# Graph attention with two score operands: the own row's leaky rectifier split into a linear score product and a plain rectified copy

## The chip, the cores and the metric

The kernel runs on one core of a Trainium2 chip. The metric is the device time of one execution in microseconds; before the change it is 4514.4 us, the median of three runs (4511.78 to 4515.8). The profiled execution took 4519.67 us, of which 4517.9 us lie between its first and its last instruction (the span).

## The reference, cut to what matters

Four graph networks run one after the other over 50,000 nodes of 128 features and 25,000 edges; each ends in a residual sum and a layer norm. The change concerns the second, three layers of an attention network (its slope is 0.2, `x` is the layer's input):

```python
for l in range(W_src.shape[0]):
    xs = x @ W_src[l]
    xd = x @ W_dst[l]
    h = jax.nn.leaky_relu(xs[src] + xd[dst], negative_slope=NEG_SLOPE)
    e = h @ att[l]
    m = jax.ops.segment_max(e, dst, num_segments=N)
    a = jnp.exp(e - m[dst])
    s = jax.ops.segment_sum(a, dst, num_segments=N)
    alpha = a / (s[dst] + 1e-16)
    out = jax.ops.segment_sum(alpha[:, None] * xs[src], dst, num_segments=N) + bias[l]
    x = jax.nn.relu(out)
```

Every node also has an edge to itself. The kernel subtracts the score of that own edge from the scores of all edges of its node, so that the own edge counts as zero: it needs e(edge) - e(own), with e(own) = att . leaky(x[dst] @ (W_src + W_dst)). Edges come sorted by destination.

## The kernel before

Edges are cut into 49 chunks of 512 (`ECH`), each four tiles of 128. The stretches of the program are: a set-up that derives weights and flags; dense layers over all nodes on four engines, while POOL scatters and gathers the index map; then eight layers over the edges: `first`, `gat2_0`, `gat2_1`, `gat2_2`, `mean`, `gat4_0`, `gat4_1`, `heads`. Between two of them all engines meet (`end_phase`). The change concerns the set-up and the three `gat2` layers.

Each `gat2` layer keeps the state of every destination in SBUF (`state`, features by edge slots). In the order of one chunk, with the engine that does it:

- `ga` (POOL): four indirect DMAs gather 128 source rows each into one of a ring of buffers, 13 or 14 deep (`COUNT`, kind `G`). A gather waits until `ct` of the chunk that used the buffer has read it.
- `sp` (VectorE, L1112): a scan that spreads each destination's state over its edges, in place in `state`.
- `sf` (TensorE, L1534): the spread state times `gB` = `gS` + `gD`, the own row before its rectifier, into bank 1. `eb` (ScalarE, L1581) copies it to a buffer of kind B, `lb` (VectorE, L1649) applies the leaky rectifier there: max(0.2 x, x).
- `pr` (TensorE, L1539 and L444): the spread state times `gD` plus the gathered row, transposed, into bank 0. `ea` (ScalarE, L1585) copies it to a buffer of kind A, `la` (VectorE, L1649) is its leaky rectifier.
- `sc` (TensorE, L1475): for each term four products of 128 rows by 32 columns. The pad `attp` holds the attention vector in one column, `nattp` its negative, so that the two terms add att . leaky(A) - att . leaky(B) into the chunk's row of bank 2. L1649 is the line of both rectifiers.
- For a group of 8 chunks (5 or 4 at the ends, seven groups in all) the softmax chain follows: `ev`, `m1`, `mrow`, `m2`, `mcol`, `m3`, `ex`, `s1`, `srow`, `s2`, `scol`, `s3`, `fin`, `fo`. The `m` and `s` steps are VectorE's (`m1` and `s1` open with L1400 and L1434), `mrow` to `fin` are TensorE's, `ev`, `ex` and `fo` (L1363, L1368, L1380) are ScalarE's. `fo` brings the weights.
- With the weights of its group, a chunk is combined: `ld` (a load of the own rows by SyncE), `mh` and `mg` (ScalarE, L1596, scale rows by weights), `ct` (TensorE, L444, transposes and adds), `cs` (VectorE, L1628, a scan over the destination's edges), `rl` (ScalarE, L1604, bias and rectifier), `rw` (TensorE, L450, product with the next layer's weights), `re` (ScalarE, L1607), `st` (SyncE stores rows), `ps` (VectorE, L1633, puts the result into `state`).
- `gat2_0` also transposes the spread state and stores it (`ot`, `oe`, `os`); `gat2_2` has no `rw` but a residual and a layer norm (`rt`, `y`, `bs`, `bv`, `sd`, `rs`, `no`, `xt`, `xe`, where `y` is L1659 and `no` L1141).

The order on each engine is written by hand: `ORDER` gives for each layer a period per chunk, a start of the combine steps behind the score steps, and for each step an engine and an offset; `turns_of` sorts the steps of each engine by (chunk times period + offset). The numbers set nothing but this order. Each engine goes through its list strictly in order, and each step waits for the counts of the steps that it needs. The last chunks of a layer follow a second list with a period of their own, the tail.

## Time and profile before

| | value |
|---|---|
| median of 3 runs | 4514.4 us |
| profiled execution / its span | 4519.67 us / 4517.9 us |
| TensorE busy | 3713.5 us (82%) |
| VectorE busy | 3504.0 us (78%) |
| ScalarE busy | 2774.0 us (61%) |
| POOL busy | 2564.7 us (57%) |
| both rectifiers, L1649, 294 times | 196.6 us, 673 ns each |
| mean granted TensorE clock | 0.912 of 2.4 GHz |

PE is TensorE's product, PEld its weight load, DVE VectorE, ACT ScalarE, SP SyncE. Busy time is what an engine spent on instructions; a share of it over the whole span is an average over stages with different limits, so a stage has to be read alone. fp32 products show as two instructions each (x8 for four). A row of the timeline gives start, duration, engine, line, instruction, what it writes and reads, and in brackets the idle time ahead of it with what ended it; `L429` and `L435` are waits of a queue. "issue" is idle time in which the engine waited for nothing that the profile shows.

### The profile page before, as it was taken

To read this page: it belongs to the slowest core of one execution; us is meant where nothing else is said; L and a number is where in the kernel's file an instruction comes from. 1 tells how busy PE (TensorE), PEld (TensorE's weight loads), DVE (VectorE), ACT (ScalarE), POOL (GpSimd) and SP (SyncE) were. 2 spreads that over 40 slices of the span, in tenths; PEclk is the share of its full clock that TensorE was granted. 3 is DMA by queue.
4 is the path that set the end of the run, shared out by engine and by line. 5 is a ranking of instruction groups with operands and counts; after the bars stand their busy time and mean duration, and the time that the engine had idled before them with its cause. 6 is when DMAs were issued, how large, how long until landed. Compare 5 with 4: busy or idle time off the path is not lost. (4 is left out here: it accounts for less than half of the span.)

```text
span 4517.9 us, 90945 instructions
## 1 busy us (share of the span) xinstructions
PE 3713.5 (82%) x28779; PEld 3013.3 (67%) x28779; DVE 3504.0 (78%) x10891; ACT 2774.0 (61%) x6709; POOL 2564.7 (57%) x2460
## 2 busy tenths in 40 slices
PE   4999999999997998897897787588677567588886
PEld 3989988898895665565465454477566455477776
DVE  6988888888895554786786689577688688688887
ACT  2766666666674664687577589777434233276776
POOL 3777777777200002773773656077676477367764
PEclk9999999999999999998998889699899688688998
DMA  3554477777543333564344245333466244312221
GB/s 99 165 153 164 159 232 247 234 251 246 192 153 105 111 108 93 145 170 133 82 134 125 78 134 147 95 94 98 109 165 168 82 124 129 87 54 66 66 62 47
DMA packets 669815, 599.40 MB, mean 133 GB/s; under 512 B 75978, under 2 KB 531101, under 8 KB 669284
## 3 DMA queue, kind: packets, MB, share of 16 engines
q1 hardware_dynamic: 586228, 442.35, 31.1%
q0 software_dynamic: 83184, 152.34, 13.0%
q8 instruction: 172, 2.82, 0.3%
q14 instruction: 231, 1.89, 0.1%
HBM read 262.59 MB, written 334.60 MB: 132 GB/s over the span
## 5 line engine op out<-in xcount | busy, mean ns | idle before, releaser
L1101 POOL DMA_INDIRECT work<-table,grow x1176 | 1307.1, 1111 | 1362.4 <-SPq L429 918.4
L439 PE MATMUL bank<-ident,work 128*128 128x128 f32 x6664 | 1021.0, 289 | 297.8 <-DMA work<-table,grow 80.2
L439 PEld LDWEIGHTS bank<-ident,work 128*128 128x128 f32 x6664 | 802.6, 149 | 435.2 <-issue 131.8
L963 ACT ACTIVATE work<-bank 128x512 f32<-128x512 f32 x882 | 516.0, 596 | 313.3 <-PE bank L450 195.7
L444 PEld LDWEIGHTS bank<-ident,work 128*128 128x128 f32 x2548 | 331.4, 156 | 286.7 <-issue 242.7
L450 PE MATMUL bank<-gS,work 128*128 128x128 f32 x3528 | 502.3, 287 | 12.1 <-ACT work L1604 6.1
L444 PE MATMUL bank<-ident,work 128*128 128x128 f32 x2548 | 397.4, 301 | 122.2 <-issue 99.8
L450 PEld LDWEIGHTS bank<-gS,work 128*128 128x128 f32 x3528 | 446.2, 198 | 61.9 <-issue 36.0
L845 POOL DMA_INDIRECT work<-in_x,work x392 | 381.7, 974 | 122.3 <-issue 111.2
L1112 DVE TENSOR_TENSOR_SCAN work<-same,work 128x512 f32<-128x512 uint8 x343 | 433.7, 1264 | 5.3 <-SPq L429 4.1
L1628 DVE TENSOR_TENSOR_SCAN work<-same,work,bank 128x512 f32<-128x512 uint8 x258 | 328.6, 1274 | 89.8 <-PE bank L444 48.7
L1022 DVE TENSOR_SCALAR work<-work,mv,rs 128x128 f32<-128x128 f32 x1176 | 329.7, 359 | 48.4 <-issue 48.1
L450 PE MATMUL bank<-V,work 128*128 128x128 f32 x2352 | 331.9, 285 | 12.1 <-ACT work L1821 7.5
L450 PEld LDWEIGHTS bank<-V,work 128*128 128x128 f32 x2352 | 294.1, 196 | 32.8 <-ACT work L961 16.5
L1946 ACT ACTIVATE work<-work,alc 128x128 f32<-128x128 f32 x784 | 244.9, 390 | 80.7 <-PE bank L439 79.6
L1649 DVE SCALAR_TENSOR_TENSOR work<-work 128x512 f32<-128x512 f32 x294 | 196.6, 673 | 115.1 <-ACT work L1585 113.2
L1881 POOL DMA_INDIRECT out<-work,first_row x196 | 201.4, 1027 | 139.5 <-ACT work L1141 83.3
L1101 POOL DMA_INDIRECT work<-table,mean_w x196 | 204.5, 1043 | 124.4 <-SPq L429 64.9
L828 POOL DMA_INDIRECT node_row<-work x196 | 197.6, 1008 | 121.0 <-issue 63.5
L1004 DVE BATCH_NORM_STATS2 st<-work 128x6 f32<-128x128 f32 x1176 | 248.7, 273 | 0.2
L1141 ACT ACTIVATE work<-work,neg_mean,rs 128x128 f32<-128x128 f32 x588 | 240.8, 483 | 12.4 <-DVE neg_mean L1131 12.0
L1539 PE MATMUL bank<-work,gD 128*128 128x512 f32 x294 | 181.5, 702 | 55.4 <-DMA work<-table,grow 55.2
(317 smaller groups left out, 7810.7 us busy)
## 6 DMA issues: line engine op xcount, KB each, us to landing
table<-work SPq DMA_DIRECT2D x931, 256.0 KB, 2.3
work<-table SPq DMA_DIRECT2D x245, 256.0 KB
work<-own SPq DMA_DIRECT2D x147, 256.0 KB, 2.9
work<-in_x SPq DMA_DIRECT2D x98, 256.0 KB, 3.7
out<-work SPq DMA_DIRECT2D x98, 256.0 KB
own<-work SPq DMA_DIRECT2D x98, 256.0 KB
work<-table,grow POOLq DMA_INDIRECT x1176
staged<-work POOLq DMA_DIRECT2D x49, 256.0 KB
```

The costliest lines, as they stand in the source:

```text
L439: ins = nc.tensor.transpose(dst[:, j * P:(j + 1) * P], src[:, j * P:(j + 1) * P], ident[:, :])
L444: ins = nc.tensor.matmul(dst[:, j * P:(j + 1) * P], src[:, j * P:(j + 1) * P], ident[:, :], start=first and j == 0, stop=last and j == TIL ...
L450: ins = nc.tensor.matmul(dst[:, j * P:(j + 1) * P], src[:, j * P:(j + 1) * P], mat[:, :], start=True, stop=True)
L845: pool.indirect_dma_start(rows(xring[n])[:, j, :], None, a["x"], bass.IndirectOffsetOnAxis(ap=cols[:, t:t + 1], axis=0)).then_inc(s_xg[n], 16)
L963: ins = nc.scalar.activation(d[buf][l], bank[l][:, :], ACT.Copy)
L1004: ins = v.bn_stats(st[:, l, j, :], of[:, j * P:(j + 1) * P])
L1022: ins = v.tensor_scalar(to[:, j * P:(j + 1) * P], of[:, j * P:(j + 1) * P], mv[:, l, j, 0:1], rs[:, l, j:j + 1], ALU.subtract, ALU.mult)
L1101: pool.indirect_dma_start(rows(into)[:, j, :], None, table[number][0:TAB + EP if layer == "heads" else TAB, :], bass.IndirectOffsetOnAxis( ...
L1112: nc.vector.tensor_tensor_scan(piece, same_as_before(layer, i), piece, start, ALU.mult, ALU.add).then_inc(S["sp"].sem, 1)
L1141: ins = nc.scalar.activation(to[:, j * P:(j + 1) * P], src[:, j * P:(j + 1) * P], ACT.Identity, bias=neg_mean[:, n, j:j + 1], scale=rs[:, ...
L1628: v.tensor_tensor_scan(along(layer, into), same_as_before(layer, i), along(layer, bank[4 + i % 2][:, :]), start, ALU.mult, ALU.add).then_i ...
L1946: ins = nc.scalar.activation(to[:, j * P:(j + 1) * P], b[:, j * P:(j + 1) * P], ACT.Copy, scale=col)
```

## The change

With r(x) = max(x, 0), the leaky rectifier is leaky(x) = 0.2 x + 0.8 r(x), so the own row's score is 0.2 att . own + 0.8 att . r(own), and att . own = (gB att) . state is a linear function of the spread state, whose vector `lin` = gB att can be worked out once. The change has these parts:

- `eb` becomes a rectifier (`ACT.Relu`) out of bank 1 in place of a copy; `lb` is gone, and `sc` waits for `eb` in its place.
- `nattp` holds -0.8 att in place of -att; a third term of `sc` multiplies the spread state by the pad `srcp` with -0.2 `lin`.
- The set-up transposes the three `gB` (TensorE), copies them to `turned_b` and multiplies them with `att` into three columns, which VectorE copies to `lin0` to `lin2`. Each layer fills `srcp` at its start.
- The order table of `gat2_0` has other numbers; that of the other two loses `lb`, and the tail of `gat2_2` is moved as a whole by 3.

Cut to its core (the waits, names and the table's first line of `gat2_0`):

```diff
@@ -198,29 +198,29 @@
     "gat2_0": (64, 352,
-        "ga:pool:99 sp:dve:-47 sf:pe:27 eb:act:85 lb:dve:96 pr:pe:70 ea:act:120 la:dve:115 sc:pe:132 ot:pe:35 oe:act:86 "
+        "ga:pool:240 sp:dve:-116 sf:pe:25 eb:act:75 pr:pe:72 ea:act:123 la:dve:107 sc:pe:120 ot:pe:37 oe:act:75 "
...
@@ -320,7 +321,7 @@
             mats[f"q{h}"] = q_all[:, h * P:(h + 1) * P]
-        c = {nm: sb("c_" + nm, [P, 1]) for nm in "bm b1 bz gb0 gb1 gb2 att0 att1 att2 vb1 vb2".split()}
+        c = {nm: sb("c_" + nm, [P, 1]) for nm in "bm b1 bz gb0 gb1 gb2 lin0 lin1 lin2 att0 att1 att2 vb1 vb2".split()}
         bc = {"gb2": mats["gb2_rows"]}
@@ -368,7 +369,7 @@
         for text, layers, per in (
-                ("sp", LAYERS[1:], ECH), ("pr ea sc", SOFT, ECH), ("sf eb la lb", GAT2, ECH),
+                ("sp", LAYERS[1:], ECH), ("pr ea sc", SOFT, ECH), ("sf eb la", GAT2, ECH),
                 ("mg", GAT2 + ["mean"] + GAT4, ECH), ("mh", GAT2 + GAT4, ECH), ("ct cs", GAT2 + ["mean"] + GAT4, ECH),
@@ -468,6 +469,7 @@
         turned = work[:, 7 * P:16 * P]
+        turned_b = work[:, 12000:12000 + 3 * P]
         tcol = work[:, 16 * P:16 * P + NT]
@@ -554,7 +556,7 @@
         V_SET = "clear lines heads cont ends q0b asd q0e gB q1b V3m q1e turned tot lin".split()
-        P_SET = "heads rrow q0r turn q0c q1r q1c lin tr".split()
+        P_SET = "heads rrow q0r turn q0c turn_b q1r q1c lin tr".split()
 
@@ -710,6 +712,8 @@
             link(v.tensor_tensor(mats["Wxi"][:, :], turned[:, P:2 * P], ident[:, :], ALU.add))
+            pe_done(dve, "turn_b")
+            link(v.tensor_copy(turned_b, bank[2][:, P:4 * P]))
             reached("turned")
@@ -719,6 +723,8 @@
             link(v.tensor_tensor(mats["Wz"][:, :], b3[:, 0:P], mats["W1a"][:, :], ALU.add))
+            for l in range(3):
+                link(v.tensor_copy(c[f"lin{l}"][:, :], b3[:, P + 64 + l:P + 65 + l]))
             link(v.tensor_tensor(c["bz"][:, :], b3[:, P:P + 1], c["b1"][:, :], ALU.add))
@@ -779,6 +785,10 @@
             to_columns("q0c")
+            set_done(pe, "gB")
+            for l in range(3):
+                last = t.transpose(bank[2][:, (1 + l) * P:(2 + l) * P], mats[f"gB{l}"][:, :], ident[:, :])
+            reached(last, "turn_b")
             set_done(pe, "q1b")
@@ -793,6 +803,8 @@
                 t.matmul(b3[:, P + 8 * k:P + 8 * k + 8], T_(2 + k), comb[k], start=True, stop=True)
+            for l in range(3):
+                t.matmul(b3[:, P + 64 + l:P + 65 + l], turned_b[:, l * P:(l + 1) * P], c[f"att{l}"][:, :], start=True, stop=True)
             for h in range(HEADS):
@@ -1540,11 +1552,11 @@
                     pe.wait_ge(S["la"].sem, S["la"].done(layer, i))
-                    pe.wait_ge(S["lb"].sem, S["lb"].done(layer, i))
+                    pe.wait_ge(S["eb"].sem, S["eb"].done(layer, i))
                     q, _ = turn_of(layer, i)
                         chain_wait(pe, layer, q - 1, "ev")
-                    ins = score(pe, layer, i, ((attp, buf(layer, "A", i)), (nattp, buf(layer, "B", i))), bank[2])
+                    ins = score(pe, layer, i, ((attp, buf(layer, "A", i)), (nattp, buf(layer, "B", i)), (srcp, part(layer, i))), bank[2])
                 elif name == "ot":
@@ -1578,7 +1590,7 @@
                     act.wait_ge(S["sc"].sem, S["sc"].done(layer, i - COUNT[layer]["B"]))
-                    ins = nc.scalar.activation(buf(layer, "B", i), bank[1][:, :], ACT.Copy)
+                    ins = nc.scalar.activation(buf(layer, "B", i), bank[1][:, :], ACT.Relu)
                 elif name == "ea":
@@ -1636,17 +1648,18 @@
             link(dve, v.tensor_copy(attp[:, PADC:PADC + 1], c[f"att{k}"][:, :]))
-            link(dve, v.tensor_scalar(nattp[:, PADC:PADC + 1], c[f"att{k}"][:, :], -1.0, None, ALU.mult))
+            link(dve, v.tensor_scalar(nattp[:, PADC:PADC + 1], c[f"att{k}"][:, :], SLOPE - 1.0, None, ALU.mult))
+            link(dve, v.tensor_scalar(srcp[:, PADC:PADC + 1], c[f"lin{k}"][:, :], -SLOPE, None, ALU.mult))
 
                     spread(dve, layer, i)
-                elif name in ("la", "lb"):
-                    dve.wait_ge(S["e" + name[1]].sem, S["e" + name[1]].done(layer, i))
-                    b = buf(layer, name[1].upper(), i)
-                    v.scalar_tensor_tensor(b, b, SLOPE, b, ALU.mult, ALU.max).then_inc(S[name].sem, 1)
+                elif name == "la":
+                    dve.wait_ge(S["ea"].sem, S["ea"].done(layer, i))
+                    b = buf(layer, "A", i)
+                    v.scalar_tensor_tensor(b, b, SLOPE, b, ALU.mult, ALU.max).then_inc(S["la"].sem, 1)
                 elif name == "cs":
```

The rows below give an instruction's place, its line, kind, and what it writes and reads. In the changed kernel lines lie 12 or 13 higher behind the set-up: L1662 is the old L1649, L1640 the old L1628, L1645 the old L1633, L1124 the old L1112, L1412 and L1446 the old L1400 and L1434, L1487 the old L1475, L1416 and L1438 the old L1404 and L1426.

VectorE in `gat2_0`, where one group's `m1` follows a spread; before:

```order
1225 L1112 SCALAR_TENSOR_TENSOR work<-same,work 128x512
1226 L1400 SCALAR_TENSOR_TENSOR seg<-cc,seg 128x129
1227 L1401 SCALAR_TENSOR_TENSOR seg<-cc,seg 128x129
1228 L1649 SCALAR_TENSOR_TENSOR work<-work 128x512
1229 L1404 SCALAR_TENSOR_TENSOR seg<-frow,bank 1x128
1230 L1405 SCALAR_TENSOR_TENSOR seg<-brow,bank 1x128
1231 L1406 COPY erow<-seg 1x32x4
1232 L1407 COPY erow<-seg 1x32x4
1233 L1649 SCALAR_TENSOR_TENSOR work<-work 128x512
1234 L1426 SCALAR_TENSOR_TENSOR seg<-pre,bank,seg 128x129
1235 L1427 SCALAR_TENSOR_TENSOR seg<-suf,bank,seg 128x129
1236 L1428 TENSOR_TENSOR seg<-seg 128x129
```

and now, the same place:

```order
1222 L1124 SCALAR_TENSOR_TENSOR work<-same,work 128x512
1223 L1412 SCALAR_TENSOR_TENSOR seg<-cc,seg 128x129
1224 L1413 SCALAR_TENSOR_TENSOR seg<-cc,seg 128x129
1225 L1416 SCALAR_TENSOR_TENSOR seg<-frow,bank 1x128
1226 L1417 SCALAR_TENSOR_TENSOR seg<-brow,bank 1x128
1227 L1418 COPY erow<-seg 1x32x4
1228 L1419 COPY erow<-seg 1x32x4
1229 L1662 SCALAR_TENSOR_TENSOR work<-work 128x512
1230 L1645 SCALAR_TENSOR_TENSOR work<-same,work 128x512
1231 L1438 SCALAR_TENSOR_TENSOR seg<-pre,bank,seg 128x129
```

Of the two L1649 on either side of `m2` (L1404 to L1407) the first, `lb`, is gone, and the state copy L1633, which stood behind `m3`, is now ahead of it (L1645 ahead of L1438).

VectorE in `gat2_2`, from the end of a group's `m3` (L1429) to its `s1` (L1434); before:

```order
2037 L1429 TENSOR_TENSOR seg<-seg 128x129
2038 L1649 SCALAR_TENSOR_TENSOR work<-work 128x512
2039 L1628 SCALAR_TENSOR_TENSOR work<-same,work,bank 128x512
2040 L1112 SCALAR_TENSOR_TENSOR work<-same,work 128x512
2041 L1649 SCALAR_TENSOR_TENSOR work<-work 128x512
2042 L1128 RECIPROCAL rs<-sd 128x4
2043 L1130 TENSOR_TENSOR rs<-rs,firstf 128x4
2044 L1131 SCALAR_TENSOR_TENSOR neg_mean<-mv,rs 128x4
2045 L1434 TENSOR_TENSOR seg<-seg,sp_col 128x1
```

and now:

```order
2004 L1441 TENSOR_TENSOR seg<-seg 128x129
2005 L1662 SCALAR_TENSOR_TENSOR work<-work 128x512
2006 L1640 SCALAR_TENSOR_TENSOR work<-same,work,bank 128x512
2007 L1124 SCALAR_TENSOR_TENSOR work<-same,work 128x512
2008 L1140 RECIPROCAL rs<-sd 128x4
2009 L1142 TENSOR_TENSOR rs<-rs,firstf 128x4
2010 L1143 SCALAR_TENSOR_TENSOR neg_mean<-mv,rs 128x4
2011 L1446 TENSOR_TENSOR seg<-seg,sp_col 128x1
```

The second L1649, behind the spread L1112, is gone; nothing else moved.

TensorE in `gat2_0`, one score and what follows it; before:

```order
845 L1475 MATMUL bank<-work,attp 32x128 x4
846 L1475 MATMUL bank<-work,nattp 32x128 x4
847 L1539 MATMUL bank<-work,gD 128x512
848 L444 MATMUL bank<-ident,work 128x128 x4
849 L1534 MATMUL bank<-work,gB 128x512
```

and now:

```order
847 L1487 MATMUL bank<-work,attp 32x128 x4
848 L1487 MATMUL bank<-work,nattp 32x128 x4
849 L1487 MATMUL bank<-work,srcp 32x128 x4
850 L1551 MATMUL bank<-work,gD 128x512
851 L445 MATMUL bank<-ident,work 128x128 x4
852 L1546 MATMUL bank<-work,gB 128x512
```

The third row of L1487, on `srcp`, is new, and the next chunk's product L1539 (now L1551) stands behind it.

## Rows read from the trace of the kernel before

Times are from the start of the span.

**Rows 1.** Windows: stretch, length; busy PE, PEld, DVE, ACT, POOL; clock, DMA, GB/s.
```profile
1772.00:2131.00 359.00, 300.29 (x2324) 209.92 (x2324) 267.79 (x444) 260.89 (x694) 219.86 (x196) 0.94 0.52 144
2131.00:2479.00 348.00, 285.38 (x2128) 190.62 (x2128) 268.70 (x445) 235.99 (x644) 221.42 (x196) 0.92 0.40 112
2479.00:2925.00 446.00, 322.71 (x2128) 204.34 (x2128) 349.07 (x984) 339.39 (x902) 217.40 (x198) 0.84 0.42 116
```

**Rows 2.** POOL, gather phases of layers one, two: busy, mean ns, idle, releasers.
```profile
L1101 POOL DMA_INDIRECT work<-table,grow x196 | 219.9, 1122 | 682.0 <-SPq L429 604.9 <-issue 57.4 <-PE bank L444 19.7
...
L1101 POOL DMA_INDIRECT work<-table,grow x194 | 219.5, 1132 | 121.3 <-SPq L429 62.4 <-issue 55.5 <-PE bank L444 3.4
```

**Rows 3.** Waits of PE, layer one.
```profile
PE bank L1539 <- DMA work<-table,grow: 27.6, 23, 4.5
```

**Rows 4.** Windows: the even middle of each of the three layers.
```profile
1872.00:2072.00 200.00, 183.08 (x1512) 130.40 (x1510) 167.46 (x272) 166.92 (x449) 142.65 (x128) 1.00 0.60 166
2251.00:2411.00 160.00, 146.10 (x1195) 98.15 (x1194) 142.42 (x238) 132.24 (x362) 126.68 (x110) 0.99 0.50 137
2599.00:2779.00 180.00, 144.71 (x1022) 92.18 (x1020) 162.55 (x460) 160.94 (x432) 106.07 (x95) 0.91 0.50 137
```

**Rows 5.** Waits of POOL in layer three: total us, times, longest.
```profile
POOL work L1101 <- PE bank L444: 66.7, 25, 13.8
```

**Rows 6.** Timeline of ACT, layer three: an even chunk, then a turn.
```profile
2663.15 1.26 ACT L1596 ACTIVATE work<-work,asc 128x128 f32<-128x128 f32 x4
2669.46 1.27 ACT L1596 ACTIVATE work<-work,asc 128x128 f32<-128x128 f32 x4
...
2701.82 0.28 ACT L1380 ACTIVATE alc<-bank 128x128 f32<-128x128 f32 x1 [1.76 <-PE bank L1355]
```

**Rows 7.** Source L1101: one gather, ns min/median/max.
```profile
L1101 POOL DMA_INDIRECT work<-table,grow x1176: 939/947/2783, 1773.2 to 3836.8; - x196
```

**Rows 8.** Timeline, layer two: two gathers, and VectorE beside the second.
```profile
2297.22 0.94 POOL L1101 DMA_INDIRECT work<-table,grow  x1 [0.30 <-PE bank L444]
2298.47 1.94 POOL L1101 DMA_INDIRECT work<-table,grow  x1 [0.30 <-issue]
...
2298.41 1.25 DVE L1112 TENSOR_TENSOR_SCAN work<-same,work 128x512 f32<-128x512 uint8 x1
```

**Rows 9.** Groups of DVE, gather phase of layer two.
```profile
L1649 DVE SCALAR_TENSOR_TENSOR work<-work 128x512 f32<-128x512 f32 x94 | 62.8, 676 | 34.3 <-ACT work L1585 34.3
L1112 DVE TENSOR_TENSOR_SCAN work<-same,work 128x512 f32<-128x512 uint8 x49 | 62.0, 1266 | 0.2
L1633 DVE SCALAR_TENSOR_TENSOR work<-same,work 128x512 f32<-128x512 uint8 x34 | 23.1, 680 | 0.0
```

**Rows 10.** Timeline of PE, a score of layer one: start, us.
```profile
1939.81 0.43 PE L1475 MATMUL bank<-work,attp 128*32 128x128 f32 x8
1940.06 0.40 PE L1475 MATMUL bank<-work,nattp 128*32 128x128 f32 x8
```

**Rows 11.** Page, groups: the row products, two instructions each.
```profile
L450 PE MATMUL bank<-gS,work 128*128 128x128 f32 x3528 | 502.3, 287 | 12.1 <-ACT work L1604 6.1
```

**Rows 12.** Timeline of DVE, layer three, where the turn changes.
```profile
2681.21 0.67 DVE L1649 SCALAR_TENSOR_TENSOR work<-work 128x512 f32<-128x512 f32 x1
...
2690.55 0.66 DVE L1649 SCALAR_TENSOR_TENSOR work<-work 128x512 f32<-128x512 f32 x1
```

**Rows 13.** Groups by form: ScalarE out of a bank, without and with a bias.
```profile
L1283 ACT ACTIVATE work<-bank 128x512 f32<-128x512 f32 x49 | 29.5, 602 | 1.9 <-PE bank L439 1.9
L1277 ACT ACTIVATE work<-bank,c_bz 128x512 f32<-128x512 f32 x49 | 33.6, 686 | 20.1 <-PE bank L1245 20.0
```

**Rows 14.** Group by form: ScalarE exponential, SBUF, no bias.
```profile
L1369 ACT ACTIVATE seg<-seg 128x129 f32<-128x129 f32 x42 | 12.4, 294 | 0.0
```

**Rows 15.** Timeline of DVE in the set-up.
```profile
49.25 1.73 DVE L710 COPY work<-bank 128x512 f32<-128x512 f32 x3
57.93 0.16 DVE L726 COPY src<-bank 128x1 f32<-128x1 f32 x1
```

21 lines of the change are left out of this document (11 added, 10 removed).

## The prediction, made before the changed kernel was run

> **What bounds the kernel now.** I call gat2_0, gat2_1 and gat2_2 layers one, two and three. I read the windows first, cut where the vector engine starts each layer. The three layers take 359, 348 and 446 us, together 1153 us of a 4517.9 us span [rows 1], and the change reaches nothing else but the set-up. No engine is full in any of them: the highest share is TensorE's 300 of 359 us. So the next question is who waits for whom, layer by layer.
>
> Layers one and two are paced by the gathers. POOL issues 196 of them per layer; in layer two's gather phase they are 219.5 us of busy time with 55.5 us of issue gaps between, and only 3.4 us of waiting for a free buffer, so POOL runs without a pause for some 280 us [rows 2]; the remaining 66 us are a tail in which only softmax and combine are left. In layer one POOL also waits 19.7 us for buffers that TensorE's combine transposes free [rows 2], and TensorE in turn waits 27.6 us for gathered rows [rows 3]: two engines chasing each other through a ring of 13 buffers. In the even middle of layer one TensorE is busy 183 of 200 us, in layer two 146 of 160 [rows 4]. That is the first thing to be afraid of, since the change gives TensorE more to do.
>
> Layer three is different. POOL waits 66.7 us there for buffers [rows 5], so gathers aren't the pace; in its even middle ScalarE is busy 160.9 and VectorE 162.6 of 180 us, TensorE 144.7 [rows 4]. Inside a group of eight chunks the same ScalarE instruction comes back after 2669.46 - 2663.15 = 6.31 us, with ScalarE running back to back; between groups, where the softmax chain sits, ScalarE stands still and waits for TensorE and VectorE, 1.76 us of it ahead of the chain's last copies [rows 6].
>
> **The change part by part.**
>
> *VectorE loses one rectifier per chunk* (lb, half of the L1649 instructions): 147 of them at 0.67 us, 98 us of VectorE. What that is worth depends on what stands behind it.
>
> In layer two nothing waits long for VectorE, but the gathers feel it. One gather takes 947 ns at the median and 939 at the least [rows 7], while their mean in layers one and two is 1122 and 1132 ns [rows 2]. Laid beside VectorE's own timeline, the long ones are those that fall on instructions with two operands in SBUF (L1649, L1112, L1633): the gather at 2298.47, under a spread, takes 1.94 us, the one before it 0.94 [rows 8]. In layer two's gather phase the excess is 219.5 - 194 x 0.947 = 35.8 us. The three kinds that go with it take 62.8 + 62.0 + 23.1 = 147.9 us of VectorE [rows 9]; the removed half of L1649 is 31.4 us, 21% of that, so its share of the excess is 7.6 us. The Trainium skill states the same sharing: in the GPSIMD Engine Reference, section Specifications, GpSimd's SBUF interfaces are shared with VectorE and contend with instructions that have two SBUF inputs. The trace agrees with it, by the 1.94 us beside the 0.94.
>
> *TensorE gains a third score term* (four 32-column products on the spread state). A term's busy stretch is 0.40 us, but the second starts 0.25 us after the first, since they overlap [rows 10]; so each chunk costs TensorE 0.25 us more: 49 x 0.25 = 12.3 us per layer. If the terms didn't overlap it would be 49 x 0.40 = 19.6 us. By the Trainium skill (TensorE: Matmul & The Clock Gate, section Back-to-back issue gap) pairs of weight load and product with 128 columns are sustained at about 81 ns each; the eight instructions of a term would then take 0.65 us, 95 us over the three layers as an estimate from that page. The row speaks against it here: eight start within 0.25 us.
>
> Layer one: TensorE + 12.3, the gathers - 7.6. Its waits for gathers, 27.6 us [rows 3], can absorb most of the addition, because the new term stands both between a buffer's release and the next product and inside the period. The hand-written order also moves: spreads run a chunk earlier, the own-row store goes out behind the row store, and the chain's closing product goes ahead of the row product, which brings the weights up to 502.3/441 = 1.1 us sooner [rows 11] in each of five groups; against that the m3 step goes behind a state copy of 0.6. I take - 2 us. Ends: - 13 (all of 7.6 and five times 1.1) and + 12 (nothing of the 12.3 is absorbed).
>
> Layer two: same order, so only the two effects. The gather phase could shorten by 7.6; but TensorE has 14 us idle in 160 [rows 4] and needs 0.25 x 28 chunks = 7 of them. About half of the gain survives the handing back and forth: - 4 us. Ends: - 8 and + 4.
>
> Layer three: in the even chunks ScalarE sets 6.31 us and nothing changes. At a group's end the removed instruction stands twice in VectorE's queue ahead of chain steps: at 2681.21 ahead of m1, and at 2690.55 ahead of s1 [rows 12]. VectorE runs back to back there, so each costs 0.58 us start to start, 1.16 us per group, and the chain's result is what ScalarE's 1.76 us wait ends on [rows 6]. Six group ends give - 7 us; the gather-paced groups at the layer's start add - 1. TensorE's extra 0.25 us falls into its own waits; next in line behind the removed instruction is the table load that ScalarE does ahead of the exponential. - 8 us. Ends: - 15 (each group end gives twice the 1.16, because TensorE's wait for VectorE shrinks there too and it falls to its lower clock later) and + 1 (ScalarE alone sets every stretch).
>
> *ScalarE's copy becomes a rectifier without a bias.* A copy out of a bank takes 602 ns, a rectifier with a bias column 686 [rows 13]. Is it the function or the column that costs 84 ns? An exponential without a bias column takes 294 ns over 129 elements [rows 14]; taking 383 elements off the copy at (602 - 294)/383 = 0.80 ns each puts both on one line, so the function costs nothing. I take zero, with + 84 ns x 147 = 12 us of ScalarE as the other end, of which only the 4 us in layer three would show. The Trainium skill (ScalarE: Activation LUTs, section What ACT_TABLE_LOAD costs) gives 186 ns plus 0.833 per element, and 93 ns more for each pointer operand: by that too the rectifier costs what the copy did. No table load is added, since the same layers already run rectifiers between exponentials.
>
> *Set-up.* Three transposes on TensorE lie beside VectorE's work. VectorE gets a copy of 384 columns, 1.73 x 384/1152 = 0.58 us, and three one-column copies of 0.16 us, 0.19 with their link [rows 15], 0.57; VectorE runs back to back there, and the first scatter and the first dense work wait for its end. TensorE's three one-column products delay its last signal by perhaps 0.2. Each layer's start gets one more linked one-column instruction, again 0.19: 0.6 for three. Together + 1.9 us; ends + 1.5 and + 3.
>
> Sum: 1.9 - 2 - 4 - 8 = - 12.1 us. The profiled execution took 4519.67 us for its 4517.9 us span, 5 us over the median of 4514.4; the difference goes onto the median: 4514.4 - 12 = 4502.
>
> **Rivals.**
> - *Full relief.* The gathers' 7.6 us come in whole in both layers and ScalarE's standstill at group ends shrinks further: 1.9 - 8 - 8 - 12 = - 26, 4488 us. For it: POOL's unbroken run in layer two. Against it: TensorE at 91% there.
> - *Covered.* The rectifier stood in idle time, the gathers collide with something else, ScalarE keeps its pace: 1.9 - 4 (layer three alone) = - 2, 4512 us. For it: VectorE waits 34.3 us ahead of its rectifiers for ScalarE in layer two's gather phase [rows 9], so part of what goes is refilled by waiting.
> - *TensorE becomes the bound.* In layer one's middle it has 17 us idle in 200 [rows 4]; if these are latencies that can't be filled, each score pushes the next product, its transposes, the freeing of buffers and so the gathers: + 12 in layer one, + 4 in layer two, + 2 set-up, - 6 in layer three = + 12, 4526 us. It decides once a chunk's TensorE work passes what POOL needs for four gathers, 4 x 1.12 + 57.4/49 = 5.65 us [rows 2]; of the 359/49 = 7.3 us per chunk TensorE is busy 300/49 = 6.1 [rows 1], so by its busy time it is past it already, and only its overlaps save it. Against it: TensorE's 27.6 us of waiting. The page's 81 ns would be this one made worse; I give that 1 in 100.
>
> **How the numbers follow.** Forecast 0.47 (4495 to 4509, a part of it inside the bound of no change); full relief 0.17; covered 0.22; TensorE bound 0.14. A measurement of this kernel can tell about 0.2%, 9 us, from no change. Faster by over 9 us: 0.17 and 0.40 of the forecast, 0.57. Slower by over 9 us: 0.12 of the TensorE case and 0.02 unnamed, 0.14. Within: the rest, 0.29. The range takes in full relief and covered and stops short of the slower one: 4483 to 4518.
>
> **What would show it.** Right: the gathers' mean in layer two near 1.09 us instead of 1.132; layer two shorter by about 4 us, all ahead of its last gather; in layer three the even period still 6.31 us, but group ends about 1.2 us shorter; the rectifier out of the bank at about 0.60 us. Wrong: the gathers' mean unchanged; TensorE at 95% or more in the middle of layer one with that layer longer; a rectifier at 0.68 us; score terms starting 0.4 us apart.

## The result: 0.65% faster, and the profile after

The changed kernel takes 4491.5 us (median of 9 runs, 4475.9 to 4500.5), the kernel before, measured beside it, 4515.9 us (9 runs, 4511.8 to 4537.0): a ratio of 0.9935 with a 95% interval of 0.9921 to 0.9950. That is 24.5 us less by the medians, where 12 were forecast. Measured again later, the same kernel gave 0.9949 (0.9932 to 0.9967). The profiled execution took 4493.13 us for its 4491.2 us span.

The three layers first, cut again where VectorE starts each; behind them the even middle of each. Columns as in [rows 1]: length; busy PE, PEld, DVE, ACT, POOL; clock, DMA share, GB/s.

```profile
1776.00:2126.00 350.00, 303.98 (x2716) 219.23 (x2716) 240.72 (x397) 262.62 (x694) 204.83 (x196) 0.95 0.55 148
2126.00:2462.00 336.00, 291.98 (x2520) 199.41 (x2520) 240.85 (x395) 237.37 (x644) 207.54 (x196) 0.93 0.41 116
2462.00:2896.00 434.00, 322.22 (x2520) 206.57 (x2520) 320.69 (x936) 338.31 (x902) 213.29 (x196) 0.87 0.42 120
1876.00:2076.00 200.00, 187.36 (x1789) 137.79 (x1789) 149.33 (x242) 170.05 (x457) 130.32 (x125) 1.00 0.63 170
2246.00:2406.00 160.00, 155.04 (x1463) 108.00 (x1465) 131.18 (x221) 135.90 (x370) 114.96 (x108) 1.00 0.50 140
2582.00:2762.00 180.00, 146.21 (x1271) 94.03 (x1272) 155.39 (x455) 167.99 (x453) 110.48 (x101) 0.97 0.51 144
```

Measured between VectorE's first instructions of each layer, the layers take 349.8, 336.5 and 433.6 us, where the kernel before took 359.3, 347.2 and 442.7 (the mean layer, which has nothing of the change, starts at 2921.7 before and 2895.9 after). So each layer gave 9 to 11 us, almost alike: - 9.5, - 10.7, - 9.1. The stages behind, which the change doesn't touch, moved by + 7 and - 9 us between the two profiles; a stage of a single profile is good for no more than some 5 us. TensorE is now busy 155.04 of 160 us in the even middle of layer two, against 146.10 in [rows 4], and the layer is shorter all the same.

POOL's gathers in the three layers (count, busy us, mean ns, then the idle time ahead by what ended it), and TensorE's waits for gathered rows in layers one and two (total us, times, longest), answering to [rows 2, 3, 5]:

```profile
L1113 POOL DMA_INDIRECT work<-table,grow x196 | 204.8, 1045 | 688.9 <-SPq L430 604.4 <-issue 56.8 <-PE bank L445 27.8
L1113 POOL DMA_INDIRECT work<-table,grow x196 | 207.5, 1059 | 121.8 <-SPq L430 60.4 <-issue 56.4 <-PE bank L445 5.0
L1113 POOL DMA_INDIRECT work<-table,grow x196 | 213.3, 1088 | 192.2 <-SPq L430 67.6 <-PE bank L445 63.7 <-issue 60.8
...
PE bank L1551 <- DMA work<-table,grow: 19.3, 16, 4.5
PE bank L1551 <- DMA work<-table,grow: 9.1, 5, 2.5
```

A gather's mean fell from 1122 to 1045 ns in layer one, and over the whole of layer two from 221.42 / 196 = 1130 to 1059: 14 to 15 us less issue time in each, where 7.6 were forecast. TensorE's wait for them in layer one fell from 27.6 to 19.3 us. Not all of that reaches the layers. From the start of a layer's first gather to the end of its last, the phase shrank in layer two from 280.9 to 268.9 us, nearly by the 14 us. In layer one it shrank from 296.9 to 289.4 only, since POOL's wait for free buffers rose from 19.7 to 27.8 us. What follows the last gather of layer two takes 63 to 70 us in every profile here, so this layer is as long as its gather phase lets it be.

Three rows on single edits: the rectifier out of the bank on ScalarE, a score of layer one with its three terms on TensorE (start, us), and the set-up's three new copies on VectorE with the wait ahead of them and the transposes' copy.

```profile
L1593 ACT ACTIVATE work<-bank 128x512 f32<-128x512 f32 x147 | 86.2, 586 | 49.0 <-PE bank L1546 36.9 <-PE bank L1487 11.9
...
1931.86 0.43 PE L1487 MATMUL bank<-work,attp 128*32 128x128 f32 x8
1932.11 0.40 PE L1487 MATMUL bank<-work,nattp 128*32 128x128 f32 x8
1932.32 0.40 PE L1487 MATMUL bank<-work,srcp 128*32 128x128 f32 x8
...
52.15 0.56 DVE L716 COPY work<-bank 128x384 f32<-128x384 f32 x1
57.84 0.29 DVE L725 TENSOR_TENSOR seg<-bank,seg 128x128 f32<-128x128 f32 x1 [0.75 <-PE bank L809]
58.17 0.54 DVE L727 COPY c_lin<-bank 128x1 f32<-128x1 f32 x3
```

### The profile page after: what moved, and what is told of

The parts are those of the page before. It is cut to its first block and busy times, and to the rows that moved or that the text cites. A ratio compares the mean times of both kernels' runs of the same rounds, so it can differ in the third digit from the quotient of the medians.

```text
span 4491.2 us, 93176 instructions
## 1 busy us (share of the span) xinstructions
PE 3741.1 (83%) x29964; PEld 3046.8 (68%) x29964; DVE 3424.3 (76%) x10751; ACT 2777.0 (62%) x6709; POOL 2532.6 (56%) x2460
## 5 line engine op out<-in xcount | busy, mean ns | idle before, releaser
L1113 POOL DMA_INDIRECT work<-table,grow x1176 | 1277.5, 1086 | 1369.0 <-SPq L430 920.3
L445 PEld LDWEIGHTS bank<-ident,work 128*128 128x128 f32 x2548 | 327.4, 155 | 268.7 <-issue 236.5
L1124 DVE TENSOR_TENSOR_SCAN work<-same,work 128x512 f32<-128x512 uint8 x343 | 434.0, 1265 | 5.3 <-SPq L430 4.1
L1640 DVE TENSOR_TENSOR_SCAN work<-same,work,bank 128x512 f32<-128x512 uint8 x258 | 328.7, 1274 | 76.9 <-PE bank L440 39.4
L451 PEld LDWEIGHTS bank<-V,work 128*128 128x128 f32 x2352 | 300.2, 200 | 31.8 <-ACT work L973 16.2
L1153 ACT ACTIVATE work<-work,neg_mean,rs 128x128 f32<-128x128 f32 x588 | 240.7, 482 | 12.2 <-DVE neg_mean L1143 11.8
L845 POOL DMA_INDIRECT grow<-node_row,work x196 | 188.4, 961 | 69.1 <-issue 63.5
L1991 DVE TENSOR_TENSOR_SCAN work<-same,work,bank 128x512 f32<-128x512 uint8 x168 | 207.5, 1266 | 16.1 <-issue 14.2
```

The lines of the kernel that those rows point to most:

```text
L445: ins = nc.tensor.matmul(dst[:, j * P:(j + 1) * P], src[:, j * P:(j + 1) * P], ident[:, :], start=first and j == 0, stop=last and j == TIL ...
L451: ins = nc.tensor.matmul(dst[:, j * P:(j + 1) * P], src[:, j * P:(j + 1) * P], mat[:, :], start=True, stop=True)
L1113: pool.indirect_dma_start(rows(into)[:, j, :], None, table[number][0:TAB + EP if layer == "heads" else TAB, :], bass.IndirectOffsetOnAxis( ...
L1124: nc.vector.tensor_tensor_scan(piece, same_as_before(layer, i), piece, start, ALU.mult, ALU.add).then_inc(S["sp"].sem, 1)
L1153: ins = nc.scalar.activation(to[:, j * P:(j + 1) * P], src[:, j * P:(j + 1) * P], ACT.Identity, bias=neg_mean[:, n, j:j + 1], scale=rs[:, ...
L1640: v.tensor_tensor_scan(along(layer, into), same_as_before(layer, i), along(layer, bank[4 + i % 2][:, :]), start, ALU.mult, ALU.add).then_i ...
```

## What a long gather waits for

Beside VectorE's timeline the gathers of the kernel after show a sharper picture than "contention". Two pairs, each a VectorE instruction and the gather that starts about when it does:

```profile
2315.56 1.25 DVE L1124 TENSOR_TENSOR_SCAN work<-same,work 128x512 f32<-128x512 uint8 x1
2315.62 1.95 POOL L1113 DMA_INDIRECT work<-table,grow  x1 [0.31 <-issue]
...
2294.34 0.94 POOL L1113 DMA_INDIRECT work<-table,grow  x1 [0.30 <-issue]
2294.36 1.26 DVE L1124 TENSOR_TENSOR_SCAN work<-same,work 128x512 f32<-128x512 uint8 x1
```

The gather that starts 0.06 us behind the spread's start ends 0.76 us after the spread's end (2317.57 and 2316.81). The one that starts 0.02 us ahead of it takes 0.94. This holds in the three layers of all 14 profiles: the 574 gathers that a spread held longest ended 0.75 to 0.76 us after its end, at whatever point within it they had started; a gather that falls on the first 0.05 us or so goes either way. Behind L1645 and L1662, the other kinds with two wide SBUF operands, it is 0.81 to 0.82 us (314 gathers, but for one of 0.85). Beside L1640, which has one operand in PSUM, 360 gathers took at most 0.95 us at any offset; longer ones were held by an instruction ahead of it or behind it. So a gather doesn't share with such an instruction; it waits for its end.

The chain's instructions over 128x129 with two SBUF operands hold a gather in the same way. Where one stands directly behind a spread, the gather waits for both, as here in layer one of the kernel before, where the gather ends at 2013.68, 0.82 us after L1443:

```profile
2011.36 1.25 DVE L1112 TENSOR_TENSOR_SCAN work<-same,work 128x512 f32<-128x512 uint8 x1
2011.59 2.09 POOL L1101 DMA_INDIRECT work<-table,grow  x1 [0.30 <-issue]
2012.54 0.32 DVE L1443 SCALAR_TENSOR_TENSOR seg<-pre,bank,seg 128x129 f32<-128x129 uint8 x1
```

This allows the excess over 0.945 us to be booked on the instruction that a gather waited for last, by these end-to-end distances (all 196 gathers of each layer, worked out from the two traces' timelines):

| held by: gathers, us | layer one, before | layer one, after | layer two, before | layer two, after |
|---|---|---|---|---|
| rectifiers (L1649; L1662) | 37, 12.6 | 11, 2.5 | 28, 10.2 | 10, 3.6 |
| spread (L1112; L1124) | 23, 10.4 | 28, 12.2 | 34, 16.9 | 26, 12.6 |
| state copy (L1633; L1645) | 12, 3.1 | 13, 3.3 | 16, 8.2 | 13, 5.1 |
| narrow instructions, the rest | 18, 8.4 | 10, 1.6 | 8, 0.8 | 8, 1.0 |
| not held | 106 | 134 | 110 | 139 |

In layer two 6.6 of the 14 us saved were the rectifiers' own; the other 7 came because fewer gathers met the spread and the state copy. In layer one 10.1 of the 15 were the rectifiers' own, and 6.8 came from the narrow instructions: six gathers were held past a spread by L1443 before, and none is now. That is the order table's doing, since the kernel with the old order has six of them again (old_order, below). The spreads and state copies hold a little more than before there.

VectorE stands still longer in both layers, and a gather issued then is never held. But this alone doesn't say how many gathers meet a spread: in layer one they didn't become fewer, and a kernel with the same idle time (no_term, below) books 21.4 us on spreads and state copies in layer two, where the kernel after has 17.7 and the kernel before 25.1. The phase between the two engines counts as well, and no run holds it fixed.

## The experiments

The question is what the removed instruction gave back: its two operands (the gathers' relief) or VectorE's time. Theory P says the operands; theory V the time; the place of the time in the queue (L) and TensorE's work (T) are further rivals. Each kernel ran in five rounds beside the kernel before. Measured together, on one chip and against the same runs of the kernel before, were term_only, x_sbuf and old_order; x_one, la_half and after_again; x_behind, no_term and la_short; x_tiny, x_one_again and la_half_again. The layers' lengths come from one profile each; where two kernels are compared the ratio decides, and best between kernels measured together.

| kernel | ratio (95%) | layers one, two, three, us | gathers' mean, ns |
|---|---|---|---|
| before | 1 | 359, 347, 443 | 1122, 1130, 1098 |
| term_only | 0.9976 (0.9962 to 0.9991) | 362, 343, 439 | 1103, 1097, 1114 |
| x_sbuf | 0.9984 (0.9969 to 1.0000) | 361, 347, 448 | 1099, 1107, 1114 |
| x_one | 0.9988 (0.9973 to 1.0003) | 355, 342, 446 | 1060, 1086, 1074 |
| x_one_again | 0.9961 (0.9946 to 0.9976) | 354, 343, 444 | 1060, 1062, 1069 |
| x_behind | 0.9982 (0.9965 to 0.9998) | 356, 342, 442 | 1097, 1095, 1037 |
| x_tiny | 0.9948 (0.9934 to 0.9961) | 351, 343, 437 | 1067, 1082, 1073 |
| after | 0.9935 (0.9921 to 0.9950) | 350, 337, 434 | 1045, 1059, 1088 |
| after_again | 0.9949 (0.9932 to 0.9967) | 347, 333, 432 | 1054, 1048, 1074 |
| old_order | 0.9938 (0.9916 to 0.9960) | 355, 338, 437 | 1065, 1069, 1070 |
| no_term | 0.9938 (0.9922 to 0.9955) | 346, 337, 436 | 1054, 1096, 1055 |
| la_half | 0.9932 (0.9912 to 0.9951) | 348, 333, 439 | 1038, 1024, 1057 |
| la_half_again | 0.9904 (0.9888 to 0.9919) | 347, 335, 432 | 1040, 1044, 1079 |
| la_short | 0.9913 (0.9898 to 0.9929) | 349, 332, 437 | 1050, 1033, 1042 |

### One part alone

**term_only**: the kernel before with the third score term. Its pad `srcp` stays zero here, so the linear part adds nothing to the scores.

```diff
-ins = score(pe, layer, i, ((attp, buf(layer, "A", i)), (nattp, buf(layer, "B", i))), bank[2])
+ins = score(pe, layer, i, ((attp, buf(layer, "A", i)), (nattp, buf(layer, "B", i)), (srcp, part(layer, i))), bank[2])
```

> The kernel before with the third score term alone: its pad holds zeros, so it adds nothing to the scores but costs TensorE the same 0.25 us a chunk. If TensorE had absorbed it in its waits (as forecast): 0 to 6 us over the kernel before, 4516 to 4522 us. If TensorE were the bound in layers one and two, as the third rival had it: 49 x 0.25 us in each, 24 us, and some of it in layer three: 4538 us or more.

Measured: 0.9976, some 11 us less where 0 to 6 more were expected. So TensorE's added work is not to be seen in the time at all. In layer two its busy time rose by 2.6 us, and its wait for gathered rows fell from 18.9 to 16.8. Nothing here explains a gain of 0.1 to 0.4%; the gathers' means in layers one and two are 19 and 33 ns shorter, presumably because the work shifts them against VectorE; no run shows it.

**old_order**: the kernel after with layer one's order of before.

```diff
 "gat2_0": (64, 352,
-    "ga:pool:240 sp:dve:-116 sf:pe:25 eb:act:75 pr:pe:72 ea:act:123 la:dve:107 sc:pe:120 ot:pe:37 oe:act:75 "
+    "ga:pool:99 sp:dve:-47 sf:pe:27 eb:act:85 pr:pe:70 ea:act:120 la:dve:115 sc:pe:132 ot:pe:35 oe:act:86 "
...
```

> The changed kernel with the order of layer one as it was before (without the removed step). If the new order table is what made layer one 9.5 us shorter, the layer goes back to about 357 us and the whole to about 4499 us. If the fewer collisions did it, layer one stays near 350 to 352 us and the whole within 3 us of the changed kernel's 4491 us. I expect the second, with 1 to 2 us for the order.

Measured: 0.9938, the same as the kernel after. But in the profile layer one takes 355.0 us, nearer to the 357 of the theory that the order did it. The six profiles of kernels with the new order and nothing added (after, after_again, no_term, la_half twice, la_short) have 346.1 to 349.8. The gathers held past a spread by L1455, the old L1443, are back, with the narrow instructions at 7.2 us. The ratio of 7 runs neither bears this out nor excludes it (its interval is 10 us to either side), and the other layers, whose order is the same in both, lie 1 to 5 us above the two profiles of after too. So how much of layer one's gain is the order's stays open.

### Something in the removed one's place

Each of these is the kernel after, with one more step `lb` per chunk on VectorE. Unlike the rectifier that was removed, it doesn't wait for ScalarE's copy, and TensorE doesn't wait for it; what that dependence alone was worth, no run shows.

A first one, x_psum, was to read one operand from PSUM bank 2 and one from SBUF. Theory P expected 4496 to 4503 us of it, V 4510 or more. It has no result: TensorE writes the scores into that bank meanwhile, and nothing in that kernel orders the two. It was not tried with another bank.

Then comes an instruction of the same length that reads two SBUF operands (x_sbuf) and one that reads one (x_one):

```diff
+elif name == "lb":
+    dve.wait_ge(S["lb"].sem, S["lb"].done(layer, i - 1))
+    v.scalar_tensor_tensor(q_all[:, :], q_all[:, :], 1.0, q_all[:, :], ALU.mult, ALU.max).then_inc(S["lb"].sem, 1)   # x_sbuf
+    v.tensor_reduce(cy[:, 3:4], q_all[:, :], mybir.AxisListType.X, ALU.max).then_inc(S["lb"].sem, 1)                 # x_one
```

> The same with an idle instruction of the same length whose two operands both lie in SBUF. Theory P: the gathers' mean goes back to 1.12 to 1.13 us and the gain of layers one and two is gone, with TensorE's added term still in: 4512 to 4525 us, at least 12 us above the kernel with the PSUM operand. Rival V: no difference from the kernel with the PSUM operand, both 4510 us or more.

> The changed kernel with an instruction added for every chunk of the three layers, in the removed rectifier's place on VectorE and ahead of the other rectifier: the largest element of each row of a 128x512 float array in SBUF, read as one operand, its result kept in one spare column. It costs about as long as the removed one (0.6 us), but reads one SBUF operand where the removed one read two. The same place with two SBUF operands gave 0.998 of before, gathers of 1.10 to 1.11 us in all three layers. Theory P (what the change gave back is the gathers' relief from an instruction that reads two SBUF operands): the gathers stay near 1.05 to 1.07 us, layers one and two stay near 350 and 338 us, layer three, where VectorE's time counts as well, goes back to 438 to 443; ratio to before 0.994 to 0.997. Rival V (VectorE's own time is what was freed): as with two operands, 0.998 or more and layers of about 360, 346 and 448 us.

Measured: 0.9984 with two operands, 0.0046 above old_order beside it. The rectifier's place, refilled, takes back most of what the change gave; 0.9984 of 4515.9 is 4509 us, a little under both theories (4510 or more), and the gathers stay under P's 1.12 us. With one operand 0.9988, and 0.9961 on another chip. P had 0.994 to 0.997, V 0.998 or more: the first is V's, the second P's. The layers, 355, 342 and 446 us, lie between what the two had. What settles it is the kernel measured beside: x_one is 0.0039 above after_again, and the 0.9961 belongs to a measurement in which all ratios read lower (x_one_again, below). So one operand costs nearly what two do.

The operand matters to the gathers as P says. A gather beside the instruction with two operands (x_sbuf) and one beside that with one operand (x_behind, below), each started 0.08 us into it:

```profile
2247.56 0.66 DVE L1661 SCALAR_TENSOR_TENSOR q_all<-q_all 128x512 f32<-128x512 f32 x1
2247.64 1.41 POOL L1113 DMA_INDIRECT work<-table,grow  x1 [0.30 <-issue]
```

```profile
2229.52 0.68 DVE L1661 TENSOR_REDUCE cy<-q_all 128x1 f32<-128x512 f32 x1
2229.60 0.94 POOL L1113 DMA_INDIRECT work<-table,grow  x1 [0.30 <-issue]
```

But the time doesn't follow it. With one operand layer two's gathers have less excess (1086 and 1062 ns against 1107) and TensorE's wait for them is down from 16.2 to 9.6 us, about the value of the kernel after; what is back are its waits for VectorE, for `la` and for a group's first maxima. Waits of TensorE in layer two, x_one and then after:

```profile
PE bank L1551 <- DMA work<-table,grow: 9.6, 8, 2.3
PE bank L1487 <- DVE work L1665: 9.3, 11, 1.6
PE bank L1346 <- DVE seg L1413: 5.5, 6, 1.7
```

```profile
PE bank L1487 <- DVE work L1662: 5.3, 8, 1.0
PE bank L1346 <- DVE seg L1413: 2.1, 3, 1.8
```

Layer two's gather phase is 6 us longer than in the kernel after in both profiles, and comes about in two ways: in x_one 5.4 of them are longer gathers, held by the state copy and the rectifier that is left, in x_one_again 0.7, the rest being waits for buffers. In layer three, where the gathers are no longer than in after, the layer is back at 446 us.

**x_behind**: the same one-operand instruction, directly behind `la`.

```diff
-"... sf:pe:25 eb:act:75 lb:dve:88 pr:pe:72 ea:act:123 la:dve:107 sc:pe:120 ..."
+"... sf:pe:25 eb:act:75 pr:pe:72 ea:act:123 la:dve:107 lb:dve:109 sc:pe:120 ..."
```

> The added instruction with one SBUF operand again (0.66 us per chunk on VectorE), now directly behind the rectifier that is left instead of ahead of it, so that it no longer stands between the copy's end and la's start, or between a group's maxima. Ahead of la it gave layers of 354.6, 342.4 and 445.7 us and a TensorE that waited 9.3 us for la in layer two (5.3 and 4.8 without the instruction). Theory V (VectorE's time as such, wherever it stands): layers of about 355, 342 and 446 us again, ratio 0.997 to 1.001. Rival L (what counted is that it delays la and the group's chain, which TensorE waits for): TensorE's wait for la in layer two falls to 4 to 6 us, layers of 350, 338 and 440 us or less, ratio 0.993 to 0.996.

Measured: 0.9982, as V says, although TensorE's wait for `la` in layer two fell to 5.6 us as L says. The 0.66 us came out elsewhere: more gathers meet the spread, 42 of 196 in layer two were held by one (24 in x_one), and their mean is 1095 ns with no second operand in the added instruction. So the place changes which wait the time shows in, not how much it is: x_behind is 0.0044 above no_term beside it.

**x_tiny**: four copies of one column instead.

```diff
...
+    for n in range(4):
+        ins = v.tensor_copy(tiny[:, n:n + 1], c[f"lin{k}"][:, :])
+    ins.then_inc(S["lb"].sem, 1)
```

> Where x_one had one instruction over 128x512, four copies of one 128x1 column stand now (0.15 us each by such copies in the traces, 0.6 us in all), so that VectorE is occupied as long and touches almost no SBUF. Theory V (VectorE's time as such bounds the layers): layers of about 355, 342 and 446 us, ratio 0.997 to 1.001. Rival G (in layers one and two the time goes by the gathers, which the wide operands stretch; VectorE's time counts in layer three alone): gathers of 1.03 to 1.06 us in layers one and two, these layers at 350 and 337 us or less, layer three at 440 to 446, ratio 0.994 to 0.997.

Measured: 0.9948, in G's range, but the run doesn't decide what it was made for. Independent small copies overlap, so the four take 0.31 us in all and not 0.6:

```profile
2301.76 0.31 DVE L1663 COPY tiny<-c_lin 128x1 f32<-128x1 f32 x4
```

Gathers of 1067 and 1082 ns are above G's 1.03 to 1.06 us as well, and of the layers, 351, 343 and 437 us, the second is V's. As a second point on V's line it fits, if it is held against the kernels measured beside it: 0.0013 under x_one_again with its 0.66 us, 0.0044 over la_half_again with nothing added.

**x_one_again**: x_one beside x_tiny.

> The kernel with the one wide one-operand instruction, beside x_tiny on the same chip: by both theories 0.997 to 1.000 again, gathers of 1.06 to 1.09 us. The difference of x_tiny to it is the price of the wide operand alone: nothing by V, 0.2 to 0.3% by G.

Measured: 0.9961, below the expected 0.997 to 1.000. Its difference to x_tiny, 0.0013, is less than the two intervals. Two measurements of one kernel on two chips thus lay 0.0027 apart, each outside the other's interval. The other kernel that was measured in both, la_half, moved by as much, from 0.9932 to 0.9904, so that the distance between the two is 0.0056 in one and 0.0057 in the other. What moved is then more likely the ratio of the whole measurement (the kernel before took 4529.7 us there, 4519.4 in the first) than the two kernels, and x_tiny's 0.9948 would be some 0.9975 on the scale of the first, in V's range and no longer in G's.

### The kernel after, and less on TensorE or VectorE

**after_again**: the changed kernel.

> The changed kernel once more, beside the two others on the same chip, so that they are compared with it and not only with before: ratio 0.992 to 0.995 by every theory; gathers 1.04 to 1.07 us, layers 350, 337 and 434 us, each within 3 us. The stages that the change doesn't touch (mean and the ones after it) show by their differences from the first profile how far one profile is to be trusted: 1 to 9 us per stage in the pair before and after.

Measured as expected; its layers' sum is 8 us below that of the first profile of the same kernel.

**no_term**: the kernel after without the third score term, so the scores lack the linear part of the own row.

```diff
-(nattp, buf(layer, "B", i)), (srcp, part(layer, i))), bank[2])
+(nattp, buf(layer, "B", i))), bank[2])
```

> The changed kernel without the third score product (srcp with the spread state), so that the linear part is missing from the scores: TensorE has 0.25 us a chunk less, 12.3 us per layer, and gets the same count of products as before. Added to the kernel before, the same product cost nothing (0.998). Theory T (with VectorE relieved, TensorE bounds layer two at 97% of its even middle, and the product costs there): layer two falls by 6 to 12 us to 325 to 330, layer one by 3 to 8 to 340 to 346, ratio 0.988 to 0.991. Rival N (it lies in TensorE's waits after the change too, or a lower granted clock takes it back): each layer within 3 us of 350, 337, 434, ratio 0.992 to 0.996.

Measured: 0.9938, N and not T. TensorE is 14 to 16 us less busy in layer two, and the layer is 337.1 us long, as it was with the term. Window of layer two, and TensorE's wait for gathered rows there:

```profile
2119.00:2456.00 337.00, 275.65 (x2128) 182.74 (x2128) 240.12 (x396) 235.92 (x644) 214.79 (x196) 0.95 0.41 116
```

```profile
PE bank L1551 <- DMA work<-table,grow: 25.0, 22, 2.2
```

The 9.1 us wait of the kernel after has become 25.0. POOL's 214.79 us of gathers and its gaps are the layer's pace; TensorE's 97% was close to it, but not it. The run isn't clean, though: without the term the gathers fell otherwise against VectorE and took 7.3 us more in layer two than in after, while what follows the last of them took 63 us instead of 68. The two cancel in this profile.

**la_short**: the kernel after with the rectifier that is left on 256 of 512 columns; the other columns keep their negative part whole.

```diff
-v.scalar_tensor_tensor(b, b, SLOPE, b, ALU.mult, ALU.max).then_inc(S["la"].sem, 1)
+b = b[:, 0:256]
+v.scalar_tensor_tensor(b, b, SLOPE, b, ALU.mult, ALU.max).then_inc(S["la"].sem, 1)
```

> The changed kernel with the rectifier that is left done on 256 of its 512 columns, so that half of the gathered row's features keep their negative part whole in the scores: VectorE has some 0.3 us a chunk less, 15 us per layer, half of what the change took off, and la ends sooner. If VectorE's time or la's delay still bounds the layers (V and L), each gains again by about half of what it gained by the change: 4 to 5 us per layer, ratio 0.989 to 0.992. If TensorE or the gathers bound them now (T), layers one and two stay within 2 us of 350 and 337, and only layer three gains (3 to 5 us), ratio 0.992 to 0.995.

Measured: 0.9913, in the range of V: VectorE's 228.7 us in layer two (240.9 after) go with 0.0025 under no_term beside it, about half of the change's gain, as V has it. It doesn't speak against P, since a shorter rectifier with two SBUF operands also holds the gathers for less time (layer two's mean is 1033 ns). The single profile doesn't show the gain layer by layer (349, 332, 437 us).

**la_half**: the rectifier that is left reads its first operand from PSUM bank 0.

```diff
 pr:
-pe.wait_ge(S["ea"].sem, S["ea"].done(layer, i - 1))
+pe.wait_ge(S["la"].sem, S["la"].done(layer, i - 1))
 la:
-v.scalar_tensor_tensor(b, b, SLOPE, b, ALU.mult, ALU.max).then_inc(S["la"].sem, 1)
+v.scalar_tensor_tensor(b, bank[0][:, :], SLOPE, b, ALU.mult, ALU.max).then_inc(S["la"].sem, 1)
```

> The changed kernel, with the rectifier that is left (la) reading one of its two operands from PSUM bank 0 instead of from ScalarE's copy in SBUF; the product of the next chunk then waits for la instead of for the copy. Same results, same count of instructions. Theory P: la was one of two or three instructions per chunk with two wide SBUF operands, so the gathers fall again by about what the change took off, from 1.05 to 1.00 us and about 3 us of POOL per layer at the least; layer one, which waits most for gathers, gains 3 to 8 us if TensorE's longer wait for bank 0 (la ends 0.7 us or more after the copy) is hidden, ratio 0.988 to 0.994. Rival V: the gathers keep 1.05 us or more and the later release of bank 0 costs 0 to 1 us a chunk in layer two, where TensorE is busy 97% of the even middle: ratio 0.994 to 1.004.

> The changed kernel with la's first operand from PSUM, a second time, to tell whether it beats the changed kernel: 0.9932 the first time, against 0.9949 for the changed kernel in the same call and 0.9935 in the first. By G its gathers are again the shortest (1.02 to 1.04 us in layers one and two) and the ratio 0.990 to 0.9935; if the later release of PSUM bank 0 takes it back, 0.9935 to 0.995, and the two are the same.

Measured: 0.9932 beside after_again's 0.9949, then 0.9904. Both lie in the ranges that P and then G gave (0.988 to 0.994, 0.990 to 0.9935). But the second stands in the measurement whose ratios read some 0.0027 lower, so it says what the first said. As P has it the gathers are short in layers one and two (1038 and 1024, then 1040 and 1044 ns, against 1045 and 1059, then 1054 and 1048, in after), though not the 1.00 us that P gave. `la`, as long as before, no longer holds one:

```profile
2323.64 0.69 DVE L1662 SCALAR_TENSOR_TENSOR work<-bank,work 128x512 f32<-128x512 f32 x1 [1.16 <-ACT work L1597]
2323.72 0.95 POOL L1113 DMA_INDIRECT work<-table,grow  x1 [0.30 <-issue]
```

The computation is unchanged. The kernel lies 0.0017 under after_again, some 8 us, which is inside the two intervals, and in the profiles its three layers add up to 1120.6 and 1114.1 us where after has 1119.9 and 1111.9. So that it is faster is likely and not shown.

**What follows.** Held against a kernel measured beside it without an instruction in that place, 0.66 us with two operands costs 0.0046 (x_sbuf and old_order), with one operand 0.0039 and 0.0044 (x_one and after_again, x_behind and no_term); each of these differences is good for some 0.002. So taking the instruction away is worth 0.4 to 0.5%, some 20 us, and VectorE's time makes nearly all of it. The second operand of *that* instruction is worth less than the spread of the measurements. For `la` the operand was worth 0.17%, inside the spread as well. That the time is what counts doesn't make the gathers unimportant: what VectorE has more to do also shifts its other instructions against them, and layer two is as long as its gather phase lets it be.

Three things stay open. Why the operand changes the gathers and hardly the time isn't shown; the phase of the gathers against VectorE's queue, which every one of these kernels shifts, is the only difference seen. Layer one's share of the order table is open, by old_order. And 0.2% of the gain is there already with an instruction in the place (term_only, x_sbuf), both with the third term, where TensorE merely does more. No run here gives its cause, and as the ratio of a whole measurement can move by 0.27% it may be none.

## Why the prediction was right, and where its terms were off

The direction and the range (4483 to 4518) held; the forecast size was half of the measured one. The split over the layers did not hold: - 2, - 4 and - 8 us were forecast, - 9.5, - 10.7 and - 9.1 measured, so layer three alone came out as worked out. The time lies beside the rival of full relief (4488), which had 0.17, and inside the range because the range took that rival in. The two mechanisms named, shorter gathers and shorter group ends, are in the trace; that VectorE's time counts in layers one and two beyond the operands wasn't in the sum.

1. *The gathers' share, 7.6 us a layer*: the term that failed most. It gave the removed rectifier its share of the excess by busy time, 21%. Measured are 14 to 15 us. As a share it was near: 6.6 us in layer two and 10.1 in layer one were the rectifiers' own. What was missed is the rest. In layer two the spreads and state copies held 39 gathers instead of 50, in layer one the new order took away the six that a narrow instruction had held past a spread. VectorE's idle time grew (in layer two from 348 - 268.7 = 79 us to 336 - 240.9 = 95), and a gather issued into it is held by nothing, but by the counts of layer one and of no_term this isn't the whole reason. The forecast mean of 1.09 us is 1.059.
2. *TensorE + 12.3 us in layer one, half of layer two's gain lost to it*: the size per chunk was right from start to start, 0.25 and 0.21 us (by its busy time in no_term, 14 to 16 us a layer, 0.3). The same rows speak against the 81 ns per pair (the Trainium skill, TensorE: Matmul & The Clock Gate, section Back-to-back issue gap). But no price is to be seen, by the ratios of term_only and no_term, which can tell some 7 us. The 17 and 14 us of idle time in [rows 4] were not all latencies that can't be filled: layer two filled its own to 5 us and became shorter. What took half of the gathers' gain in layer one was POOL's wait for buffers, up by 8 us. Layer one gave 9.5 instead of 2 us, inside its ends (- 13); layer two gave 10.7 instead of 4, outside them (- 8).
3. *VectorE's waits in layer two.* "In layer two nothing waits long for VectorE" was too quick. TensorE's waits for `la` and for a group's first maxima, 8.3 and 7.4 us before, fell to 5.3 and 2.1, and x_one brings them back (9.3 and 5.5). Before:

```profile
PE bank L1475 <- DVE work L1649: 8.3, 9, 1.6
PE bank L1334 <- DVE seg L1401: 7.4, 6, 1.9
```

4. *Layer three, - 8*: measured - 9.1 (- 10.3 in the second profile). The even period is 6.30 us, as it was; the group ends did it, with 3 to 4 us in two of them rather than 1.2 in each. Why these two isn't shown. The tail of `gat2_2` moved too, and not quite as a whole: `ct` by 6, `lr` and `bs` not at all; no run puts it back. The weights' step `fo` ends each: its starts in the two traces, and ScalarE's even period in the one of after:

```profile
2639.93 0.28 ACT L1380 ACTIVATE alc<-bank 128x128 f32<-128x128 f32 x1 [1.76 <-PE bank L1355]
```

```profile
2623.95 0.28 ACT L1392 ACTIVATE alc<-bank 128x128 f32<-128x128 f32 x1 [2.28 <-PE bank L1367]
2682.17 0.28 ACT L1392 ACTIVATE alc<-bank 128x128 f32<-128x128 f32 x1 [2.28 <-PE bank L1367]
...
2631.61 1.26 ACT L1608 ACTIVATE work<-work,alc 128x128 f32<-128x128 f32 x4
2637.91 0.98 ACT L1608 ACTIVATE work<-work,alc 128x128 f32<-128x128 f32 x3
```

   From one to the next: 61.89 us before (to 2701.82 in [rows 6]), 58.22 after. The granted clock in the layer's middle rose from 0.91 to 0.97 with it, as the far end of that term (- 15) had it, without the term reaching so far.
5. *The order table, up to 1.1 us in five groups*: not to be seen in the ratio (old_order 0.9938). In the profile of old_order layer one is 5 to 8 us longer, and its trace has the gathers held past a spread again, which the prediction didn't look at.
6. *The rectifier on ScalarE, 0*: right, 586 ns each, where the copy took 587.
7. *Set-up and layer starts, + 1.9*: the first scatter starts 2.56 us later (65.63 instead of 63.07), where 1.3 was expected. Missing was the 0.75 us that VectorE now waits for TensorE's last small product, since its three new ones take 1.42 us and not 0.2.

## What to carry to other kernels

An engine that seems to have time to spare may still pace its neighbours. Here POOL's gathers wait for the end of every VectorE instruction with two SBUF operands that they start in, so count which instructions hold a gather, and how many gathers meet one, rather than share out an average. Before pricing an addition to an engine that is 90% busy, ask what its remaining waits end on: here they ended on another engine's gathers, and 0.25 us a chunk more was not to be seen. And two kernels' ratios moved together by 0.27% between two measurements here, so for a few tenths of a per cent compare with a rival measured beside, and repeat both.

## What the runs showed of the hardware

- A gather that starts inside a VectorE instruction with two wide SBUF operands ends 0.75 to 0.76 us after a spread's end, 0.81 to 0.82 us after the others'; started ahead of one, be it by 0.02 us, and with no other running, it takes its 0.94 us.
- Instructions over 128x129 with two SBUF operands hold a gather too, and one directly behind a spread holds it on (2.09 us in all in the row shown).
- An instruction of 0.66 to 0.69 us with one SBUF operand, or with one in PSUM and one in SBUF, held none; nor did the scan L1640 with one operand in PSUM (360 gathers, at most 0.95 us).
- Four independent one-column copies on VectorE take 0.31 us together (a single one 0.15).
- A third term of four products with 32 columns starts 0.21 us behind the second.
